# A two-layer graph attention block whose first layer attends on h before it projects

### Which function is being tuned?

```python
h = relu(layernorm(x))                                  # [64, 128, 256]
# first layer, 4 heads: W [4, 256, 256], a [4, 512]
Wh = einsum('bnf,hfo->bhno', h, W)
f1 = einsum('bhno,ho->bhn', Wh, a[:, :256])
f2 = einsum('bhno,ho->bhn', Wh, a[:, 256:])
e = leaky_relu(f1[..., :, None] + f2[..., None, :], 0.01)
e = where(adj > 0, e, -1e9)
g = elu(einsum('bhnm,bhmo->bhno', softmax(e), Wh))      # heads side by side: [64, 128, 1024]
# second layer: the same with one head, W_out [1024, 256]
o = elu(gat(g, W_out, a_out))
y = relu(o @ w1 + b1) @ w2 + b2 + o
out = x + layernorm(y) * gamma + beta
```

### What was edited?

The product of probabilities, h and W is bracketed the other way. The split h (not transposed) is the stationary operand, and all four heads' transposed probabilities, split too, are the 512 moving columns: one graph's attended h for all heads takes two banks of `at_ps`. It is split by ScalarE and VectorE and then projected by each head's weights, both graphs of a pair side by side, into two banks named `pr_ps`. One project step does two heads for both graphs, and so do ELU and the split behind it, where before each did one graph for four heads. f1 and f2 come from four fp32 products of the transposed h with `wa`, 8 columns each. The order of steps on every engine is new, with 6 opening and 4 closing pairs in place of 5 and 3.

```diff
-            def project(p, b, g):
...
-                product(wh_ps[:, n % 2, 0:GW],
-                        [hT_hi[:, k, t] for k in range(KC)], [hT_lo[:, k, t] for k in range(KC)],
-                        [wh_hi[:, k, c] for k in range(KC)], [wh_lo[:, k, c] for k in range(KC)],
-                        ).then_inc(wh_done, 1)
+            def project_f(p):
+
+                pe.wait_ge(hT_set, count(1, p, 1))
+                if p == 0:
+                    pe.wait_ge(wa_set, KC * H * 2)
+                for b in range(2):
+                    for k in range(KC):
+                        last = pe.matmul(f_ps[:, b * 2 * H:(b + 1) * 2 * H], hT[:, k, b * N:(b + 1) * N],
+                                         wa[:, k, :, :].rearrange("p a h -> p (a h)"),
+                                         start=(k == 0), stop=(k == KC - 1))
+                last.then_inc(f_done, 1)
+
+            def project(p, j):
+
+                pe.wait_ge(at_hi_set, count(4, p, 4))
+                pe.wait_ge(at_lo_set, count(4, p, 4))
...
+                if j == 1 or later(p, 1):
+                    pe.wait_ge(y1_set, count(2, p, j))
+                for h in (2 * j, 2 * j + 1):
+                    for c in range(2):
+                        cols = slice(h * O + c * P, h * O + (c + 1) * P)
+                        last = product(pr_ps[:, h % 2, c * 2 * N:(c + 1) * 2 * N],
+                                       [wh_hi[:, k, cols] for k in range(KC)], [wh_lo[:, k, cols] for k in range(KC)],
+                                       [at_hi[:, k, h, :, :].rearrange("p b n -> p (b n)") for k in range(KC)],
+                                       [at_lo[:, k, h, :, :].rearrange("p b n -> p (b n)") for k in range(KC)])
+                last.then_inc(pr_done, 1)
...
             def attend(p, b):
...
-                for c in range(HC):
-                    last = pe.matmul(at_v[:, c * N:(c + 1) * N], wh[:, p % 3, b, c * P:(c + 1) * P],
-                                     probT[:, b, c // 2, :], start=True, stop=True)
-                last.then_inc(at_done, 1)
+                pe.wait_ge(probT_hi_set, count(2, p, b + 1))
+                pe.wait_ge(probT_lo_set, count(2, p, b + 1))
+                pe.wait_ge(h_hi_set, count(1, p, 1))
+                pe.wait_ge(h_lo_set, count(1, p, 1))
+                for k in range(KC):
+                    if b == 1:
+                        pe.wait_ge(at_lo_set, count(4, p, k + 1))
+                    elif later(p, 1):
+                        pe.wait_ge(at_lo_set, count(4, p - 1, k + 3))
...
+                    product(at_ps[:, k, :], [h_hi[:, p % 2, b, f]], [h_lo[:, p % 2, b, f]],
+                            [probT_hi[:, b, :]], [probT_lo[:, b, :]]).then_inc(at_done, 1)
...
+            def at_hi_part(p, b, k):
+                act.wait_ge(at_done, count(4, p, 2 * b + k + 1))
+                if later(p, 1):
+                    act.wait_ge(pr_done, count(2, p - 1, 2))
+                act.copy(at_hi[:, k, :, b, :], at_ps[:, k, :].rearrange("p (h n) -> p h n", h=H)).then_inc(at_hi_set, 1)
...
+            def copy_f(p):
+                dve.wait_ge(f_done, count(1, p, 1))
+                if later(p, 2):
+                    dve.wait_ge(score_set, count(2, p - 2, 2))
+                dve.tensor_copy(f_cols[:, p % 2, :, :].rearrange("p b c -> p (b c)"), f_ps).then_inc(f_set, 1)
+
+            def probT_lo_part(p, b):
+                dve.wait_ge(probT_hi_set, count(2, p, b + 1))
+                dve.tensor_tensor(probT_lo[:, b, :], sc_ps[:, b, :], probT_hi[:, b, :].bitcast(F32),
+                                  ALU.subtract).then_inc(probT_lo_set, 1)
+
+            def at_lo_part(p, b, k):
+                dve.wait_ge(at_hi_set, count(4, p, 2 * b + k + 1))
+                dve.tensor_tensor(at_lo[:, k, :, b, :], at_ps[:, k, :].rearrange("p (h n) -> p h n", h=H),
+                                  at_hi[:, k, :, b, :].bitcast(F32), ALU.subtract).then_inc(at_lo_set, 1)
```

In the steady order of TensorE (`period`), a pair's steps before and after:

```diff
             def period(i):
...
-                project(i + 2, 0, 2)
-                transpose_prob2(i - 1)
-                project(i + 2, 1, 0)
-                attend2(i - 1)
-                project_out(i, 0)
-                project(i + 2, 1, 1)
-                transpose_prob(i + 1, 0)
...
+                feed_forward2(i - 5)
+                spread_f2(i - 1, 1)
+                attend(i - 2, 1)
+                attend2(i - 4)
+                project_out(i - 3, 0)
+                project(i - 2, 0)
+                project_out(i - 3, 1)
+                transpose_h(i)
+                transpose_o(i - 4)
+                transpose_prob(i - 1, 0)
+                spread_g(i - 3)
+                project(i - 2, 1)
+                feed_forward1(i - 4)
+                project_f(i)
+                transpose_prob(i - 1, 1)
+                attend(i - 1, 0)
+                transpose_prob2(i - 3)
+                spread_f2(i, 0)
```

More of the change, by code:

```diff
@@ L52, in gat_block @@
     HC = H * O // P
[L53 to L54 removed]
+    WC = H * O
+    G = 4
     GW = WC // G
[L56 removed]
     WO = O + 2
[L58 removed]
+    assert GW == O and PAIRS % 2 == 0
     x_pairs = x.rearrange("(i b) n f -> i n b f", b=2)
@@ L359, in product @@
                 for c in range(n):
+                    if hi_ready is not None and c == n // 2:
+                        hi_ready()
                     pe.matmul(dst, w_hi[c], m_hi[c], start=(c == 0), stop=False)
@@ L541, in opening @@
-                project(1, 1, 0)
-                project(1, 1, 1)
-                transpose_prob(0, 0)
                 transpose_prob(0, 1)
-                project(1, 1, 2)
+                project_f(1)
+                attend(0, 0)
                 spread_f2(1, 0)
[L547 to L553, removed]
@@ L554, in opening @@
                 spread_f2(1, 1)
                 attend(0, 1)
-                project(2, 1, 2)
-                transpose_h(3)
[L558 to L566, removed]
+                project(0, 0)
+                transpose_h(2)
@@ L567, in opening @@
+                project_f(2)
+                project(0, 1)
+                transpose_prob(1, 0)
+                transpose_prob(1, 1)
+                attend(1, 0)
+                spread_f2(2, 0)
+                spread_f2(2, 1)
+                attend(1, 1)
+                project_out(0, 0)
+                project(1, 0)
+                project_out(0, 1)
+                transpose_prob(2, 0)
+                transpose_prob(2, 1)
+                transpose_h(3)
                 spread_g(0)
-                project(3, 1, 0)
@@ L569, in opening @@
-                project(3, 1, 1)
-                transpose_prob(2, 0)
-                attend(1, 1)
+                project(1, 1)
+                project_f(3)
+                attend(2, 0)
                 transpose_prob2(0)
-                spread_f2(2, 1)
                 spread_f2(3, 0)
-                project(3, 1, 2)
-                transpose_h(4)
[L577 to L585, removed]
-                feed_forward1(0)
[L587 to L591, removed]
+                spread_f2(3, 1)
+                attend2(0)
+                attend(2, 1)
+                project_out(1, 0)
+                project(2, 0)
+                project_out(1, 1)
@@ L592, in opening @@
+                transpose_o(0)
+                transpose_h(4)
+                transpose_prob(3, 0)
+                transpose_prob(3, 1)
+                spread_g(1)
+                project(2, 1)
+                feed_forward1(0)
+                project_f(4)
+                attend(3, 0)
+                spread_f2(4, 0)
+                spread_f2(4, 1)
                 feed_forward2(0)
                 transpose_prob2(1)
-                project(4, 1, 1)
-                project(4, 1, 2)
+                attend(3, 1)
@@ L596, in opening @@
                 attend2(1)
                 project_out(2, 0)
-                spread_f2(4, 0)
+                project(3, 0)
+                project_out(2, 1)
                 transpose_o(1)
-                attend(3, 0)
                 transpose_h(5)
-                project_out(2, 1)
+                transpose_prob(4, 0)
+                spread_g(2)
+                project(3, 1)
                 feed_forward1(1)
-                project(5, 0, 0)
-                project(5, 0, 1)
-                project(5, 0, 2)
@@ L607, in opening @@
[L607 to L612, removed]
-                transpose_prob2(2)
-                project(5, 1, 2)
-                transpose_h(6)
-                attend2(2)
-                spread_f2(4, 1)
-                transpose_prob(4, 0)
-                project_out(3, 0)
-                transpose_o(2)
+                project_f(5)
+                transpose_prob(4, 1)
@@ new lines, in closing @@
+            def closing():
+                feed_forward2(PAIRS - 9)
+                attend(PAIRS - 6, 1)
+                attend2(PAIRS - 8)
+                spread_f2(PAIRS - 5, 1)
+                project_out(PAIRS - 7, 0)
```

(265 more changed lines are left out.)

1036 lines of the change are left out of this document (493 added, 543 removed).

### Where does the old version spend its time?

How to read it: one execution, slowest core, us unless ns; L and a number is a source line. 1 busy time by engine, 2 the same in 40 slices (tenths; PEclk the granted TensorE clock), 3 DMA queues, 4 the chain that set the end, 5 groups by cost and what they waited for, 6 DMA issues and landing times.

```text
span 749.2 us, 16754 instructions
## 1 busy us (share of the span) xinstructions
PE 720.2 (96%) x5532; PEld 706.0 (94%) x5532; DVE 571.6 (76%) x1797; ACT 581.2 (78%) x1670; POOL 223.1 (30%) x270
## 2 busy tenths in 40 slices
PE   8699999999999999999999999999999999999973
PEld 5599999999999999999999999999999999999962
DVE  5765798878887777878777777877778787678765
ACT  3478887888787888878888888888888878898831
POOL 4241223332312323331232332223233222233123
PEclk9699999999999999999999999999999999999997
DMA  6100001111111011111101111100111111001011
GB/s 207 57 15 29 15 15 43 45 43 44 43 33 34 23 43 44 44 44 39 33 15 45 43 43 44 43 29 16 44 43 45 43 44 43 16 2 30 15 42 43
DMA packets 29832, 29.60 MB, mean 40 GB/s; under 512 B 1969, under 2 KB 29617, under 8 KB 29745
## 3 DMA queue, kind: packets, MB, share of 16 engines
q1 hardware_dynamic: 29746, 28.52, 12.5%
HBM read 20.13 MB, written 8.39 MB: 38 GB/s over the span
## 4 chain that ended last, share of the span: by engine, by line
PE 95%; DVE 2%; ACT 1%; issue 1%; DMA 0%; POOLq 0%; SPq 0%; DVEq 0%; ACTq 0%; POOL 0%
PE at_ps L437 15%; PE wh_ps L360 8%; PE mix_ps L360 8%; PE mix_ps L365 8%; PE wh_ps L361 8%; PE wh_ps L365 8%; PE mix_ps L361 8%; PE ffn_ps L360 4%; PE ffn_ps L361 4%; PE ffn_ps L365 4%; PE sc_ps L408 4%; PE ffn_ps L471 4%; PE sc_ps L426 4%; PE wh_ps L375 2%; PE ffn_ps L480 2%; PE mix_ps L418 1%
## 5 line engine op out<-in xcount | busy, mean ns | idle before, releaser
L1608 POOL TENSOR_TENSOR prob<-prob,pinv 128x512 f32<-128x512 f32 x64 | 70.7, 1105 | 266.2 <-DVE pinv L1125 266.2
L360 PE MATMUL wh_ps<-wh_hi,hT_hi 128*128 128x344 f32 x384 | 132.3, 347 | 7.3 <-DVE wh L1104 5.8
L360 PE MATMUL mix_ps<-wo_hi,hc_hi 128*128 128x258 f32 x512 | 131.7, 294 | 0.0
L361 PE MATMUL mix_ps<-wo_lo,hc_hi 128*128 128x258 f32 x512 | 125.2, 282 | 0.0
L437 PE MATMUL at_ps<-probT,wh 128*128 128x128 f32 x1024 | 124.9, 275 | 0.0
L361 PE MATMUL wh_ps<-wh_lo,hT_hi 128*128 128x344 f32 x384 | 124.0, 325 | 0.0
L437 PEld LDWEIGHTS at_ps<-probT,wh 128*128 128x128 f32 x1024 | 119.7, 192 | 0.0
L762 ACT ACTIVATE prob<-score,nshift 128x128 f32<-128x128 f32 x256 | 99.7, 397 | 0.0
L360 PEld LDWEIGHTS mix_ps<-wo_hi,hc_hi 128*128 128x128 f32 x512 | 96.9, 189 | 0.8
L361 PEld LDWEIGHTS mix_ps<-wo_lo,hc_hi 128*128 128x128 f32 x512 | 96.7, 189 | 0.8
L365 PE MATMUL wh_ps<-wh_hi,hT_lo 128*128 128x344 f32 x384 | 93.4, 324 | 0.0
(11 more groups left out here) (98 smaller groups left out, 1710.8 us busy)
## 6 DMA issues: line engine op xcount, KB each, us to landing
x_sb<-in_x SPq DMA_DIRECT2D x32, 256.0 KB, 2.8
xr<-in_x SPq DMA_DIRECT2D x32, 256.0 KB, 2.9
out<-out_sb SPq DMA_DIRECT2D x32, 256.0 KB, 2.2
wh_raw<-in_L_gnn_W_heads SPq DMA_DIRECT2D x2, 512.0 KB, 5.7
wo_raw<-in_L_gnn_W_out SPq DMA_DIRECT2D x1, 1024.0 KB, 7.3
w_raw<-in_L_gnn_w SPq DMA_DIRECT2D x2, 256.0 KB, 7.1
a_out_b<-in_L_gnn_a_out SPq DMA_DIRECT2D x1, 256.0 KB, 8.9
b_b<-in_L_gnn_b SPq DMA_DIRECT2D x1, 128.0 KB, 4.4
```

The lines of the kernel that those rows point to most:

```text
L360: pe.matmul(dst, w_hi[c], m_hi[c], start=(c == 0), stop=False)
L361: pe.matmul(dst, w_hi[c], m_lo[c], start=False, stop=False)
L1608: pool.tensor_tensor(prob[:, b, :, :], prob[:, b, :, :], pinv[:, b, :].rearrange("p (h m) -> p h m", m=1).to_broadcast([P, H, N]), ALU.mul ...
```

### What were the times without the change?

| | before |
|---|---|
| time, median | 751.23 us |
| the profiled execution's own time | 751.22 us |
| its span | 749.2 us |
| TensorE busy | 720.2 us (96%) |
| VectorE busy | 571.6 us (76%) |
| ScalarE busy | 581.2 us (78%) |
| GpSimd busy | 223.1 us (30%) |
| first 40 us: TensorE busy, granted clock | 29.45 us, 0.83 |
| from 700 us on: TensorE busy, granted clock | 30.76 us, 0.86 |
| ScalarE copy of 128 x 512 from PSUM to f32r (L823) | 588 ns |

### What did the forecast say?

The prediction took TensorE to bound the kernel. From 751 us it took 3 us for TensorE's work, added 13 us of waits and 8 us at the start, giving 769 us; slack made 762 us likeliest, range 743 to 778 us.

### Did it help?

Run time went up by 1.7%.

The kernel with the change takes 763.88 us, the median of 4 runs (763.66 to 764.88), against 751.31 us for the kernel before on the same chip (751.22 to 751.49). The ratio is 1.017, 95% interval 1.0152 to 1.0187: slower by 12.6 us.

A forecast was written before the change was run, and what follows sets the result against it.

The forecast's parts named there:

- the side that was given 0.71: Whole kernel: the change makes it slower, chance 0.71, against 0.22 for faster and 0.07 for within 0.2%.
- 13 us of waits for VectorE: Middle pairs: VectorE, at 95% of the pair, makes TensorE wait about 0.4 us in each, 13 us.
- TensorE's work in a pair: Each pair: between 0.35 us less and 0.15 us more, about 3 us less over 32 pairs.
- The f product: Each pair: the f columns add 8 short fp32 passes on TensorE, bounded between 0.4 and 0.9 us together.
- attend's gain: Each pair: two fp32 attends of 3.58 us become 12 products of 512 columns, 2.7 us, gaining 0.9 us.
- the projection's loss: Each pair: 36 products of 344 columns, 5.6 us, become 48 of 256, 5.75 us, losing 0.15 us.
- The bound from a transpose's pass: The f passes: their weights are as large as a transpose's, which takes 0.11 us.
- The way to a faster kernel that was named: f passes under 0.06 us each and VectorE wholly hidden keep 0.4 us a pair, against 5 us at the start: 743 us.
- a forecast of 20.7 us: Each pair: VectorE's load rises from 16.96 us to about 20.7 us, 95% of the pair.
- The start: Opening: projection no longer fills TensorE during the first softmax, as h must be attended first; 8 us added.
- slack would absorb some of the waits: Whole run: slack elsewhere absorbs some waits and some of the late start, making 762 us likeliest instead of 769 us.

The follow-up runs named there:

- VectorE relieved: Kernel with the change, but from the second pair on VectorE computes the attended h's low part for one head of four: 763.22 us, ratio 1.0172.
- the reductions moved: Kernel with the change, but VectorE's 16 opening reductions for the second layer's a-vectors stand behind the first pair's softmax sums: 762.26 us, ratio 1.0144.
- TensorE kept busy: Kernel with the change, plus 30 idle products on a matrix of ones in TensorE's wait for the first probabilities: 763.75 us, ratio 1.0177.

### Why was the prediction right, and which of its steps were wrong?

The time came out where it was forecast, 763.88 us against a likeliest 762 us and a range of 743 to 778 us, and on the side that was given 0.71. It got there by a sum in which one large term, 13 us of waits for VectorE, did not exist. That the number fits is in good part luck.

**The main cause, in two parts.** The change cost 12.6 us. First, TensorE sets the middle of the run, and its work in a pair did not shrink. The re-association makes attend cheaper, from 3.58 us for the two fp32 attends to 2.8 us for the f32r ones, but f1 and f2, which had ridden along as 8 more columns of the projection, are now a product of their own at 0.79 us. A pair costs 21.84 us where it had been 21.76 us. With only two of the f product's eight passes kept, the pair took 21.33 us and the kernel 749.75 us, 14.1 us less and below the kernel before. Second, about 10 us are paid once, by an estimate from the spacing of TensorE's products 8.8 us at the start and 1.1 us at the end. Before, TensorE had 11 of the 12 groups of the first two pairs' projection to do ahead of the first transposed probabilities, six of them once the first scores could be formed; now it must wait for that softmax, 9.4 us in one piece. With the first pair's softmax taken out of the chain, and the opening's order fitted to that, the kernel took 757.88 us, 6.0 us less, at the same 21.84 us a pair; with only the second layer's reductions in it shortened, 761.31 us.

**TensorE's work in a pair, forecast as 3 us less over the run, was 2.6 us more: the wrong sign.** Attend was put at 2.7 us and measured 2.8 us, the projection at 5.75 us and measured 5.64 us. The f product was bounded between 0.4 and 0.9 us; the sum took the middle, 0.65 us, and it measured 0.79 us. The rounding leaned the same way: 12 products at 0.23 us are 2.76 us, which makes attend's gain 0.8 us and not 0.9, and 48 x 0.12 - 36 x 0.155 makes the projection's loss 0.18 us and not 0.15. With these the terms' own middle is no gain at all. The bound from a transpose's pass, 0.11 us, was close to the truth at 0.099 us a pass. The way to a faster kernel that was named had two conditions. VectorE hidden wholly came true; passes under 0.06 us did not, and they would have kept 0.27 us a pair (0.9 - 0.15 - 8 x 0.06), not the 0.4 us that it counted. The Trainium skill, "TensorE: Matmul & The Clock Gate", section "LDWEIGHTS (loading the stationary operand)", gives the load of weights a time that goes with their columns and not with their rows; for 128 columns its formula gives 107 ns, an estimate. The trace agrees to within a tenth: 8 moving columns cost 99 ns a pass, and 128 moving columns of a transpose 110 ns.

**VectorE was forecast to make TensorE wait 0.4 us in each pair, 13 us in all. This step was wrong: it cost nothing.** The load was nearly right, 20.0 us of a pair against a forecast of 20.7 us. The conclusion from it was not. In the middle 280 us TensorE was busy for all 280 us. With 1.4 us of VectorE's work taken out of each pair the period stayed at 21.84 us and the kernel took 763.22 us, the same within the runs' scatter. The likely reason is that the new order of steps leaves other steps of TensorE between VectorE's results and their use; no run moved these steps together to show it.

**The start was forecast to cost 8 us. By the estimate from the spacing of products it cost 8.8 us, and the end, which the forecast left out, 1.1 us.** The mechanism was the one named, that attend must wait for the first softmax, and 6.0 us of it were shown by taking that softmax out. Of these, some 2.6 us go with VectorE's 16 reductions for the second layer, which the forecast did not name: they now stand in one row between the first softmax's shift and the inversion of its sums, where before they stood in two groups of eight. What stays of the start, about 3 us, was not traced to a cause. TensorE's idle time in the first 60 us does not show it: with the first softmax out of the way it was 10.1 us, against 10.55 us in the kernel before. Busy time also holds the stretches at half clock and the passage of products that stand alone.

**Why the total fitted.** The terms gave 769 us. Of these, the 13 us of waits were not there; TensorE's work was 6 us dearer than forecast, and start and end together 2 us, which makes 764 us. The 762 us were named as likeliest because slack would absorb some of the waits, and no run shows such an absorption. Two errors of opposite sign met, and that is luck.

### What carries over to other kernels?

Before re-bracketing a product, list what rides along in the old one at no cost of its own: a few appended columns can become passes that cost nearly as much as wide ones (here 99 ns with 8 moving columns, 110 ns with 128). An engine at 92% beside one at 100% is no cause for a wait by itself; test it by taking work off. In a pipelined kernel, also look at which step had filled the start, since taking it away exposes the first item's whole chain.

### What did the runs show that had not been expected?

**A row's granted clock can differ from the pace of the products.** In the profile of the change alone the row for 20 to 40 us gives a granted clock of 0.63. In the run in which VectorE computed a quarter of the attended h's low part it gives 1.00. Yet the products of 512 columns went at the same two paces in both, 0.43 us apart at first and 0.23 us apart later. The change alone:

```profile
32.97 0.63 PE L378 MATMUL at_ps<-probT_hi,h_lo 128*128 128x512 f32 x1
33.40 0.63 PE L373 MATMUL at_ps<-probT_hi,h_hi 128*128 128x512 f32 x1
...
35.93 0.39 PE L374 MATMUL at_ps<-probT_lo,h_hi 128*128 128x512 f32 x1
36.16 0.40 PE L378 MATMUL at_ps<-probT_hi,h_lo 128*128 128x512 f32 x1
```

The run with the row at 1.00:

```profile
33.95 0.63 PE L378 MATMUL at_ps<-probT_hi,h_lo 128*128 128x512 f32 x1
34.38 0.63 PE L373 MATMUL at_ps<-probT_hi,h_hi 128*128 128x512 f32 x1
...
37.15 0.40 PE L378 MATMUL at_ps<-probT_hi,h_lo 128*128 128x512 f32 x1
37.39 0.39 PE L373 MATMUL at_ps<-probT_hi,h_hi 128*128 128x512 f32 x1
```

So before a difference between two clock rows is given a price, compare the spacing of equal products.

**What the start loses arrives at the end whole.** The first product of the first projection stood at 38.70 us with the change alone, 39.68 us with VectorE relieved, 37.90 us with the reductions moved, 37.56 us with TensorE kept busy, and 36.34 us with the reductions shortened. From there to the end of the span it was 722.8 to 723.2 us in all five. In the opening of this kernel, the time of that one product is the number to watch.
